# Softmax shift: two transposes and eight-wide copies, or one transpose and one VectorE product

## The diff under test

The maxima of both groups of a half are written into one tile, those of the first group at columns 64 to 67, those of the second at 96 to 99, and one transpose brings both out. ScalarE's four copies handle only the second group (4x100 each in place of 4x200). The first group's four rows (64 to 67) are spread over all head columns by one product on VectorE, `put_first`, 4x400, which multiplies the transposed maxima, repeated along the heads, by `shift_pick`, repeated along the queries. It stands behind the first maxima of the next half, and a semaphore `first_put` tells TensorE.

```diff
--- before.py
+++ after.py
@@ -167,7 +167,7 @@
         k_lo = att("k_lo", [P, KP], F32R)
         v_t = att("v_t", [P, KP], F32)
         v_sb = att("v_sb", [P, 2, NT, KV], F32)
-        neg_max = att("neg_max", [P, 2, 2, AUG_AT], F32)
+        neg_max = att("neg_max", [P, 2, P], F32)
         shift_pick = att("shift_pick", [P, HPG], F32)
         rden = att("rden", [P, HPG, S], F32)
         o_sb = att("o_sb", [P, 2, QCOL], F32)
@@ -248,7 +248,7 @@
             q_ready qh_saved ql_saved qd_in0 qd_in1
             ctx_in0 ctx_in1 ctxt_ready ch_saved cl_saved k_ready kh_saved kl_saved v_ready vt_saved vt_ready v_saved
             k_out0 k_out1 qk_in00 qk_in01 qk_in10 qk_in11
-            sq_ready max_done shift_ready shift_put st_ready exp_saved pv_done psum_half psum_ok
+            sq_ready max_done shift_ready shift_put first_put st_ready exp_saved pv_done psum_half psum_ok
             den_ready inv_ok o_saved norm_done
             f_wo_in f_lnw_in f_woh f_wol f_step f_ath f_atl f_x0 f_x1 f_wo f_x1ok f_stat f_var f_rs f_xn f_amax f_clip
             f_inv f_qx f_gsc f_xn2 f_xq f_xqt f_xqt_put f_gate f_silu f_up f_h f_hw f_sq f_ms f_hr f_hmax f_hclip f_hinv
@@ -258,6 +258,7 @@
         block = whole.enter_context(nc.Block())
         NCONST = 6
         PUTS = HPG
+        FIRST_AT = SHIFT_AT - 32
         LEAD = 5
         XR = 6
         AUG_DMAS = AUG + 1
@@ -511,6 +512,7 @@
                     pe.wait_ge(s["vt_saved"], b)
                 elif c == 1:
                     pe.wait_ge(s["shift_put"], PUTS * (2 * (b - 2) + 1))
+                    pe.wait_ge(s["first_put"], 2 * (b - 2) + 1)
                 else:
                     pe.wait_ge(s["cl_saved"], DB * b + c - 1)
                 for t in range(NT):
@@ -539,6 +541,7 @@
                     return
                 if c == 0:
                     after(pe, s["shift_put"], PUTS * 2 * (b - 1))
+                    after(pe, s["first_put"], 2 * (b - 1))
                 project(b, c, 1, wv_hi, wv_lo, "v_ready")
 
             def transpose_v(b):
@@ -572,16 +575,15 @@
                     pe.wait_ge(s["kl_saved"], min(b + 2, B))
                 else:
                     pe.wait_ge(s["v_saved"], 2 * min(b + 2, B))
-                for g in range(2):
-                    last = nc.tensor.transpose(work(h)[0:AUG_AT, g * S:(g + 1) * S], neg_max[0:S, h, g, :],
-                                               ident[0:S, 0:S])
-                last.then_inc(s["shift_ready"], 1)
+                nc.tensor.transpose(work(h)[0:AUG_AT, 0:S], neg_max[0:S, h, 0:AUG_AT], ident[0:S, 0:S]
+                                    ).then_inc(s["shift_ready"], 1)
 
             def scores_by_key(b, h, t):
                 if not 0 <= b < B:
                     return
                 if t == 0:
                     pe.wait_ge(s["shift_put"], PUTS * (2 * b + h + 1))
+                    pe.wait_ge(s["first_put"], 2 * b + h + 1)
                 after(pe, s["exp_saved"], exps_before(b, h, t))
                 for g in (2 * h, 2 * h + 1):
                     last = nc.tensor.matmul(st_bank[0:TILE_N[t], g % 2, 0:QCOL],
@@ -928,9 +930,8 @@
                     return
                 act.wait_ge(s["shift_ready"], 2 * b + h + 1)
                 for r in range(HPG):
-                    nc.scalar.activation(q_st[SHIFT_AT:AUG_AT, b % 2, 2 * h:2 * h + 2, r * S:(r + 1) * S],
-                                         work(h)[SHIFT_AT:AUG_AT, 0:2 * S].rearrange("p (g q) -> p g q", g=2),
-                                         ACT.Copy, scale=shift_pick[SHIFT_AT:AUG_AT, r:r + 1]
+                    nc.scalar.activation(q_st[SHIFT_AT:AUG_AT, b % 2, 2 * h + 1, r * S:(r + 1) * S],
+                                         work(h)[SHIFT_AT:AUG_AT, 0:S], ACT.Copy, scale=shift_pick[SHIFT_AT:AUG_AT, r:r + 1]
                                          ).then_inc(s["shift_put"], 1)
 
             def save_out(b):
@@ -1376,8 +1377,19 @@
                 dve.wait_ge(s["sq_ready"], steps_before(b, h, r + 1))
                 if r == 0:
                     after(dve, s["shift_ready"], 2 * (b - 1) + h + 1)
-                nc.vector.tensor_reduce(neg_max[0:S, h, :, SHIFT_AT + r], sq_bank[0:S, :, 0:KP], AX_X, ALU.max,
+                to = neg_max[0:S, h, FIRST_AT:P].rearrange("p (g c) -> p g c", g=2)[:, :, r]
+                nc.vector.tensor_reduce(to, sq_bank[0:S, :, 0:KP], AX_X, ALU.max,
                                         negate=True).then_inc(s["max_done"], 1)
+
+            def put_first(b, h):
+                if not 0 <= b < B:
+                    return
+                dve.wait_ge(s["shift_ready"], 2 * b + h + 1)
+                rows = slice(FIRST_AT, FIRST_AT + HPG)
+                nc.vector.tensor_tensor(q_st[SHIFT_AT:AUG_AT, b % 2, 2 * h, :].rearrange("p (r q) -> p r q", r=HPG),
+                                        work(h)[rows, 0:S].unsqueeze(1).broadcast_to([HPG, HPG, S]),
+                                        shift_pick[rows, :].unsqueeze(2).broadcast_to([HPG, HPG, S]), ALU.mult
+                                        ).then_inc(s["first_put"], 1)
 
             def invert(b, n):
                 if not 0 <= b < B:
@@ -1399,6 +1411,7 @@
             def slot(b):
                 split_ctx(b + 1, 3)
                 maxima(b, 0, 0)
+                put_first(b - 1, 1)
                 invert(b - 3, 3)
                 maxima(b, 0, 1)
                 normalise_out(b - 3)
@@ -1411,6 +1424,7 @@
                     split_wo(1)
                 invert(b - 2, 0)
                 maxima(b, 1, 0)
+                put_first(b, 0)
                 invert(b - 2, 1)
                 maxima(b, 1, 1)
                 split_ctx(b + 2, 0)
@@ -1575,6 +1589,7 @@
 
             for b in range(B):
                 slot(b)
+            put_first(B - 1, 1)
             invert(B - 3, 3)
             normalise_out(B - 3)
             add_residual(0)
```

## The program it belongs to

```python
x = x + cross_attention(layernorm(x), ctx)    # x 32x100x512, ctx 32x361x512
#   Q: 4 groups x 4 heads x 32; K, V: 4 groups x 32, from ctx
#   scores = Q K^T / sqrt(32) + alibi + mask;  w = softmax(scores);  out = (w V) Wo
x = x + ffn(layernorm(x))                     # 512 -> 2048 -> 512, int8-like quantised activations
```

## Baseline

| what | value |
|---|---|
| median of 3 runs | 1098.56 us (1097.71 to 1098.65) |
| the profiled execution | 1097.94 us |
| its span | 1096.2 us |
| TensorE busy | 991.3 us (90%) |
| VectorE busy | 848.2 us (77%) |
| ScalarE busy | 741.6 us (68%) |
| GpSimd busy | 528.3 us (48%) |
| in the window 290 to 700 us, TensorE / VectorE / ScalarE busy | 397.33 / 333.97 / 294.58 of 410.00 us |
| the same reduction of maxima in two neighbouring slots | at 500.29 and at 515.79 us |
| share of TensorE (PE) in the chain that ended last | 76% |

### One profiled run, no edit

One profiled execution on the slowest core, in us unless ns is written; L12 is line 12 of the kernel. 1 busy time (PEld: TensorE's weight loads), 2 busy tenths in 40 slices (PEclk: granted clock), 3 DMA queues, 4 the chain that ended last, 5 costly groups with the idle time before them and its releaser, 6 DMA issues.

```text
span 1096.2 us, 17961 instructions
## 1 busy us (share of the span) xinstructions
PE 991.3 (90%) x6038; PEld 680.3 (62%) x6038; DVE 848.2 (77%) x1396; ACT 741.6 (68%) x1292; POOL 528.3 (48%) x635
## 2 busy tenths in 40 slices
PE   2654998799999999999999999769999999999997
PEld 2443998676777677767777777335555555555553
DVE  3537675357878888888888887768999899988996
ACT  3657555257767677777777777546777777777775
POOL 0003232025445544455445544656777676776663
PEclk9766999979999999999999999899999999999999
DMA  8841488765555555555555553410100111111100
GB/s 314 266 170 32 164 302 269 266 189 166 166 178 159 164 168 173 168 168 169 158 174 171 162 164 118 99 58 15 43 32 30 39 39 39 39 39 40 39 30 30
DMA packets 75865, 142.82 MB, mean 130 GB/s; under 512 B 7486, under 2 KB 34878, under 8 KB 75614
## 3 DMA queue, kind: packets, MB, share of 16 engines
q1 hardware_dynamic: 75774, 141.68, 39.8%
HBM read 95.12 MB, written 47.55 MB: 130 GB/s over the span
## 4 chain that ended last, share of the span: by engine, by line
PE 76%; DMA 7%; SPq 5%; issue 4%; ACT 4%; DVE 4%; POOL 1%; ACTq 0%; POOLq 0%; DVEq 0%
PE banks L709 15%; PE banks L524 10%; PE banks L563 8%; PE banks L761 7%; PE banks L600 7%; PE banks L587 6%; PE banks L692 6%; PE banks L517 4%; DMA x_sb<-in_x_dram 3%; PE banks L492 3%; PE banks L612 2%; PE banks L752 2%; PE banks L551 1%; ACT v_t L902 1%; PE banks L450 1%
## 5 line engine op out<-in xcount | busy, mean ns | idle before, releaser
L1379 DVE TENSOR_REDUCE neg_max<-banks 100x2 f32<-100x724 f32 x256 | 234.0, 914 | 105.6 <-PE banks L563 102.5
L1130 POOL TENSOR_TENSOR psum<-probs 128x800 f32<-128x800 f32 x64 | 122.2, 1910 | 247.2 <-PE banks L612 228.0
L923 ACT ACTIVATE probs<-banks 128x800 f32<-128x800 f32 (+1 forms) x192 | 161.4, 841 | 75.3 <-PE banks L587 74.6
L1179 POOL TENSOR_TENSOR hw_sb<-h_sb,lnw_sb 128x512 f32<-128x512 f32 x100 | 141.5, 1437 | 39.9 <-DVE h_sb L1512 39.9
L563 PE MATMUL banks<-k_st,q_st 105*100 105x362 f32 x512 | 142.2, 359 | 5.3 <-DVE neg_max L1379 2.8
L1137 POOL TENSOR_TENSOR psum<-psum,probs 128x800 f32<-128x800 f32 x64 | 121.3, 1896 | 12.1 <-ACT probs L923 3.9
L563 PEld LDWEIGHTS banks<-k_st,q_st 105*100 105x100 f32 x512 | 73.6, 169 | 56.5 <-DVE neg_max L1379 31.6
L587 PE MATMUL banks<-q_st,k_st 105*128 105x400 f32 (+1 forms) x384 | 103.0, 350 | 5.8 <-ACT probs L923 5.8
L709 PE MATMUL banks<-gate_t,xq_t 128*128 128x512 bf16 x400 | 96.7, 385 | 3.9 <-DVE rden L1388 2.6
L709 PE MATMUL banks<-up_t,xq_t 128*128 128x512 bf16 x400 | 99.6, 383 | 0.0
L1388 DVE RECIPROCAL rden<-banks 128x100 f32<-128x100 f32 x128 | 97.9, 769 | 0.0
(11 more groups left out here) (157 smaller groups left out, 2215.4 us busy)
## 6 DMA issues: line engine op xcount, KB each, us to landing
q_st<-q_scratch SPq DMA_DIRECT2D x64, 328.1 KB, 3.2
k_st<-k_scratch SPq DMA_DIRECT2D x64, 297.0 KB, 3.6
ctx_sb<-in_ctx_dram SPq DMA_DIRECT2D x64, 256.0 KB, 2.9
q_scratch<-q_hi SPq DMA_DIRECT2D x16, 800.0 KB, 4.9
k_scratch<-k_hi SPq DMA_DIRECT2D x64, 181.0 KB, 2.7
ctx_sb<-in_ctx_dram SPq DMA_DIRECT2D x32, 210.0 KB, 3.4
q_scratch<-q_lo SPq DMA_DIRECT2D x8, 800.0 KB, 7.9
xr_sb<-in_x_dram SPq DMA_DIRECT2D x25, 256.0 KB, 2.8
```

Of the source, the lines that this page charges most:

```text
L923: nc.scalar.activation(probs[0:k, t, 2 * h * QCOL:2 * (h + 1) * QCOL].rearrange("p (g q) -> p g q", g=2), st_bank[0:k, :, 0:QCOL], ACT.Exp ...
L1130: nc.gpsimd.tensor_tensor(psum2[0:TILE_N[0], part], probs[0:TILE_N[0], 0, part], probs[0:TILE_N[0], 1, part], ALU.add).then_inc(s["psum_ha ...
L1179: nc.gpsimd.tensor_tensor(hw_sb[:, part], h_sb[:, i % 2, part], lnw_sb[:, part], ALU.mult).then_inc(s["f_hw"], 1)
L1379: nc.vector.tensor_reduce(neg_max[0:S, h, :, SHIFT_AT + r], sq_bank[0:S, :, 0:KP], AX_X, ALU.max, negate=True).then_inc(s["max_done"], 1)
```

## Expected

TensorE was taken to bound the attention loop. Losses of +0.13 and +0.1 us a slot, times 32, less what later waits absorb, gave about +5 us: likeliest 1103.5 us, range 1094 to 1111.

## Measured

Slower: a run takes 1.2% more time than it did.

The changed kernel took 1111.75 us (median of 4 runs, 1110.5 to 1115.77) against 1098.61 us of the kernel before (4 runs, 1097.71 to 1100.66): a ratio of 1.0119 with a 95% interval of 1.0092 to 1.0147, or 13.1 us. Its profiled execution has a span of 1108.7 us.

The account below looks back on a forecast made before the run.

Parts of the forecast that it names:

- TensorE sets the pace and the product meets it at the third score product of each half: Attention loop: TensorE busy 397.33 of 410 us; later second maxima delay the next score weight loads, +0.13 and +0.05 to +0.2 us.
- the product's term of 0.48 us a half: VectorE's added 4x400 product, priced from a 128x400 one: 0.56 us, of which about 0.08 overlaps the next instruction.
- The sum at the top: Top of the slot: second maxima end near 510.78 in place of 510.64; third score product's weight load moves about +0.13 us.
- The second half: Second maxima end near 518.77, past the 518.72 at which the next score weights load: +0.05 to +0.2 us a slot.
- what later waits absorb: Unpriced deduction from the 32 slots' loss, as the fourth score product has room; leaves about +5 us.
- The gain of the removed transpose: TensorE, top of the slot: one shift transpose fewer between back-to-back matmuls, worth up to 0.17 us.
- the one ahead of TensorE's wait for ScalarE's copy of v_t: The other removed transpose: TensorE only reaches a wait of 0.36 us earlier, so it gains nothing.
- ScalarE's smaller copies bring nothing by themselves: ScalarE's four copies halve in size, which its queue can give back only where nobody waits.

## Review

### Why the prediction had the right direction and less than half of the size

**The main cause.** In the changed kernel the new VectorE product stands in its queue between the first and the second reduction to row maxima of each half of a slot. It delays the end of the second maxima by 0.28 us (top of the slot) and 0.59 us (second half), and TensorE, which sets the pace, waits with its third score product by query, as the maxima have to release its banks: the slot went from 15.49 to 15.90 us. With the product left out the kernel took 1094.9 us, faster than before; with the product alone added to the kernel before, its result unread, it took 1113.1 us against 1099.5 us. Most of that price comes from where the product lies: the same unread product on partitions 0 to 3, where its neighbours start, and not on 64 to 67 and 96 to 99, took 1101.4 us against 1098.8 us.

**TensorE sets the pace and the product meets it at the third score product of each half: right.** Both places were named, and the trace of after shows TensorE idle there. The direction, slower, was right. The time was forecast as 1103.5 us, range 1094 to 1111, and measured as 1111.75 us.

**The step that failed: the product's term of 0.48 us a half; it took 0.72 us of VectorE's queue.** The term was taken from a 128x400 product (0.56 us, of which 0.08 us overlap the next instruction). The duration was right (0.57 us), the overlap was not. In the second half the reciprocal started 0.83 us behind the start of the first maxima before the change, and 1.55 us behind it after. In the changed kernel the product starts 0.03 us behind the end of the maxima, not 0.08 us ahead of it, and the reciprocal 0.04 us behind the product: 0.94 + 0.61 us from the maxima to the reciprocal, where the unread product on partitions 0 to 3 took 0.83 + 0.48 us. On those partitions the forecast term fits; on 64 to 67 and 96 to 99 the product takes 0.24 us more of the queue in each second half. That decides whether the delay stays within the slack, which is the delay of the second maxima that TensorE doesn't feel: 0.33 us of delay cost TensorE nothing there, 0.38 us (a product of half the size) 0.01 us, 0.59 us 0.21 us. With the unread product added to the kernel before, the partitions made about 12 us by the ratios of the runs (1.36% with 64 to 67 and 96 to 99, 0.25% with 0 to 3), 11 us by the slots (15.97 and 15.63 us). No run put the changed kernel itself on other partitions.

The Trainium skill (VectorE: DVE Perf Modes, Two Vector instructions with no wait between them) states that a Vector instruction is held until all earlier ones have finished when its input or output starts in another quarter of 32 partitions than the last one in that memory. By that rule the product, the reciprocal behind it and the output's normalisation after the second maxima, the next to read SBUF, are held. The trace agrees for all three: in the second half the product starts 0.03 us behind the end of its predecessor and the reciprocal 0.04 us, and at the top the normalisation starts at 501.96 us, 0.03 us behind maxima that end at 501.93, while in the kernel before it starts 0.09 us ahead of their end.

**The sum at the top: +0.14 us forecast, +0.28 us measured** for the end of the second maxima. The product started 1.00 us behind the start of the first maxima and not 0.93. It had to wait for the transpose whose result it reads: that one starts 0.71 us behind them, takes 0.25 us and not the forecast 0.17, and the product follows 0.04 us later. The reciprocal followed after 0.60 us and not 0.48; the second maxima themselves were recorded 0.06 us shorter. TensorE lost 0.27 us around the third score product (its distance from the second went from 1.70 to 1.88 us, that to the fourth from 2.58 to 2.67 us), and 0.19 us a slot net of the gain of the transpose, where 0.13 was forecast.

**The second half: +0.05 to 0.2 us forecast, +0.21 us measured,** just above the upper end. The slack was read rightly from the rows: 0.48 us was to end 0.05 us beyond it. The sum then took +0.1 us, which with +0.13 us at the top is 7.4 us in 32 slots, and lowered this to about 5 us by an unpriced "what later waits absorb"; nothing was absorbed. The slot grew by 0.41 us, 13.1 us in 32 slots, and 13.1 us were measured.

**The gain of the removed transpose: 0.17 us forecast, 0.08 to 0.09 us measured.** Two transposes back to back take 0.34 us, one takes 0.25 us, so the second had cost only 0.09 us. That the one ahead of TensorE's wait for ScalarE's copy of v_t brings nothing was right within 0.02 us: with the product left out the whole gain is 0.10 us a slot, and in the changed kernel that wait grew from 0.36 to 0.45 us.

**ScalarE's smaller copies bring nothing by themselves: borne out, though no run changed them alone.** ScalarE's work in the loop fell by 19 us. With the product and the waits for it left out, transposes and copies together gave 0.36%, 4.0 us, which the 0.10 us a slot (3.2 us) of the score products' distances nearly accounts for, and 0.09 of these 0.10 us lie where the transpose at the top was removed.

**Other causes that fall.** The granted clock of the loop is 0.98 before and after, and the stages around the loop kept their length. TensorE's wait for the product's output isn't the cause, as an unread product cost as much, and between 320 and 700 us the trace of the changed kernel shows no wait of TensorE for the product. Nor is it the sheer amount of VectorE work: at half the size the unread product cost 0.32% and not half of 1.36%.

### What to carry to other kernels

Before a small instruction is put into a queue that feeds the bounding engine, count the slack at the very next instruction that this engine waits for, and all buffers that the small one keeps busy: in this kernel the product delayed a reduction when it stood ahead of it, and held a PSUM bank that TensorE wanted when it stood directly behind (1119.0 us against 1099.5 us). Take its price from rows whose neighbours lie as its own will, starting partitions included, and not from its duration. Price a removed instruction by what one takes against two back to back (0.25 and 0.34 us here), not by half of two.

### What the hardware showed that was not expected

- A VectorE product on partitions 64 to 67 and 96 to 99 between instructions that start at partition 0 lost the overlap with its predecessor and its successor: 1.55 us from the maxima to the reciprocal, against 1.31 us on partitions 0 to 3. In a loop with about 0.38 us of slack at that place the difference was 11 to 12 us of 1099.
- A VectorE product of two SBUF operands, four partitions high, took 1.37 us beside a GpSimd sum and 0.57 us without one; in the whole trace up to 2.07 us. GpSimd's sum beside it rose from 1.91 to 2.22 us.
- A single 100x100 f32 transpose on TensorE takes 0.25 us, two back to back 0.34 us.
